# Group norm and depthwise 7x7 convolution on eight cores: loads of x ahead of stores, and group statistics shared one convolution earlier

## What was changed

The loads of two more chunks, (2, 2) and (3, 0), are asked for ahead of the store that stood in front of them. In step 4 of the first group GpSimd makes the rest's low part ahead of its second add. For groups three and four (the diff's g is 1 and 2 when their statistics are shared) VectorE closes the statistics ahead of step 6's add, TensorE sums them ahead of step 7's convolution and no longer behind it, and the scale and shift follow ahead of step 7's add. From the second group on ScalarE writes the copy of the rest (`rest_copy`) behind `high`.

```diff
+    REST_LOW_FIRST = (4,)
-    LOADED_AHEAD_OF_STORE = ((3, 1), (3, 2))
+    LOADED_AHEAD_OF_STORE = ((2, 2), (3, 0), (3, 1), (3, 2))
+        def share_early(g):
+            return 0 < g < GROUPS - 1
...  GpSimd, steps
+                        if n in REST_LOW_FIRST:
+                            rest_low(g2, i2 // CHUNK)
                         pool.wait_ge(y_ready, n + 1)
...
-                    if there and i2 % CHUNK == 0:
+                    if there and i2 % CHUNK == 0 and n not in REST_LOW_FIRST:
                         rest_low(g2, i2 // CHUNK)
...  ScalarE, steps
-                    if i == SCALE_AT and not last_group(g):
+                    if i == SCALE_AT and g == 0:
                         standard_deviation(g + 1)
                     g2, i2, there = later(g, i, 4)
-                    if there and i2 % CHUNK == 0 and i2:
+                    if g == 0 and i2 % CHUNK == 0 and i2:
                         rest_copy(g2, i2 // CHUNK)
                     g2, i2, there = later(g, i, 3)
                     if there:
                         high(g2, i2)
                     g2, i2, there = later(g, i, 4)
-                    if there and i2 == 0:
-                        rest_copy(g2, 0)
+                    if there and i2 % CHUNK == 0 and (g > 0 or i2 == 0):
+                        rest_copy(g2, i2 // CHUNK)
+                    if i == TRIPLE_AT and share_early(g):
+                        standard_deviation(g + 1)
...  VectorE, steps
+                def gather_triples(g, i):
+                    take_pieces(g, i)
+                    aggregate(g + 1, NCH - 1)
+                    spread_triples(g + 1)
                 for i in range(CG):
-                    if i == SCALE_AT and not last_group(g):
+                    if i == SCALE_AT and g == 0:
                         variance(g + 1)
+                    if i == TRIPLE_AT and share_early(g):
+                        gather_triples(g, i)
                     if g * CG + i not in TAKEN:
                         add_first_half(g, i)
-                    if i == SCALE_AT and not last_group(g):
+                    if i == TRIPLE_AT and share_early(g):
+                        variance(g + 1)
+                        low(g, i + 2)
+                        reciprocal(g + 1)
+                        scale_and_shift(g + 1)
+                        continue
+                    if i == SCALE_AT and g == 0:
                         reciprocal(g + 1)
                         scale_and_shift(g + 1)
...
-                    if i == TRIPLE_AT and not last_group(g):
-                        aggregate(g + 1, NCH - 1)
-                        spread_triples(g + 1)
+                    if i == TRIPLE_AT and g == 0:
+                        gather_triples(g, i)
                         low(g, i + 2)
+                    else:
+                        take_pieces(g, i)
...  TensorE, convolve
                     if h == 0:
                         wait_first_half_free(pe, n)
+                        if i == SCALE_AT and share_early(g):
+                            pe.wait_ge(mean_ready, g + 2)
...  TensorE, steps
+                    if i == SCALE_AT and share_early(g):
+                        wait_first_half_free(pe, g * CG + i)
+                        share_triples(g + 1, False)
                     convolve(g, i)
-                    if i == SCALE_AT and not last_group(g):
+                    if i == SCALE_AT and g == 0:
                         share_triples(g + 1, False)
```

More of the change, by code:

```diff
@@ L983, in steps, with take_pieces @@
                 pieces = [(g + 1, p) for p in range(behind, NSTAT)] + [(g + 2, p) for p in range(N_EARLY[g])]
+                def take_pieces(g, i):
+                    at = sum(STAT_COUNTS[g][:i])
+                    for of, p in pieces[at:at + STAT_COUNTS[g][i]]:
+                        statistics(of, p)
+                        if p >= PER and p % PER == 0:
+                            aggregate(of, p // PER - 1)
+                def gather_triples(g, i):
+                    take_pieces(g, i)
+                    aggregate(g + 1, NCH - 1)
+                    spread_triples(g + 1)
                 for i in range(CG):
-                    if i == SCALE_AT and not last_group(g):
+                    if i == SCALE_AT and g == 0:
                         variance(g + 1)
+                    if i == TRIPLE_AT and share_early(g):
+                        gather_triples(g, i)
                     if g * CG + i not in TAKEN:
                         add_first_half(g, i)
-                    if i == SCALE_AT and not last_group(g):
+                    if i == TRIPLE_AT and share_early(g):
[5 more added lines that the diff above has]
+                    if i == SCALE_AT and g == 0:
                         reciprocal(g + 1)
```

## The program it belongs to

```python
def _gn(v, G=32, eps=1e-5):
    g = v.reshape(B_, G, C_ // G, H_, W_)
    m = jnp.mean(g, axis=(2, 3, 4), keepdims=True)
    s = jnp.var(g, axis=(2, 3, 4), keepdims=True)
    return ((g - m) / jnp.sqrt(s + eps)).reshape(v.shape)
...
out = dwconv(x, w77, 3, 3) + dwconv(x, w53, 2, 1) + dwconv(x, w35, 1, 2) + dwconv(dwconv(x, w7w, 0, 3), w7h, 3, 0) + dwconv(dwconv(x, w5w, 0, 2), w5h, 2, 0) + bias
...
x = x + _L0_conv_ref(_gn(x), ...)
```

## Baseline

| | before |
|---|---|
| time, median of 3 runs | 187.29 us (185.93 to 187.88) |
| the profiled execution's own time | 185.69 us |
| its span, slowest core (all cores) | 183.7 us (182.6 to 183.7) |
| TensorE matmul, busy | 162.5 us (88%) |
| VectorE, busy | 150.5 us (82%) |
| GpSimd, busy | 151.0 us (82%) |
| ScalarE, busy | 146.0 us (79%) |
| chain that ended last, by engine | TensorE 57%, DMA 18%, VectorE 14%, SyncE's queue 6% |
| bytes moved by DMA | 47.85 MB, mean 260 GB/s |

### Its profile

The page is one execution under the profiler, slowest core; times in us unless marked ns, Lnnn a source line. Parts: engine busy times, 40 slices in busy tenths (PEclk is TensorE's granted clock), DMA queues, the critical chain, the costliest instruction groups (busy, mean ns, idle before and its releaser), DMA issues.

```text
span 183.7 us, 5082 instructions; the slowest of 8 cores (182.6 to 183.7 us)
## 1 busy us (share of the span) xinstructions
PE 162.5 (88%) x1940; PEld 153.7 (84%) x1940; DVE 150.5 (82%) x263; ACT 146.0 (79%) x188; POOL 151.0 (82%) x208
## 2 busy tenths in 40 slices
PE   0096979989897899999998999999989999999991
PEld 0042769879896899999998999999989999999990
DVE  6788755899799999999899999999994757575752
ACT  6840288999997799799977987999869879999630
POOL 7899938958999899997969899979597999875440
PEclk9999999999999999999999999999999999999999
DMA  5999999999999999988999589999989548080485
GB/s 138 229 294 355 286 204 316 365 280 301 339 311 289 345 325 203 361 189 240 348 234 374 125 241 271 390 346 277 230 334 300 89 150 263 31 330 10 176 321 206
DMA packets 16779, 47.85 MB, mean 260 GB/s; under 512 B 2462, under 2 KB 3915, under 8 KB 16756
## 3 DMA queue, kind: packets, MB, share of 16 engines
q1 hardware_dynamic: 14097, 43.12, 72.0%
q0 software_dynamic: 1152, 2.77, 9.8%
q10 hardware_dynamic: 1507, 1.64, 2.8%
HBM read 28.05 MB, written 19.47 MB: 259 GB/s over the span
## 4 chain that ended last, share of the span: by engine, by line
PE 57%; DMA 18%; DVE 14%; SPq 6%; issue 2%; ACT 1%; ACTq 1%; DVEq 0%
PE cps L1057 25%; PE tps L1024 18%; DMA xin<-in_x_dram 15%; PE cps L1068 12%; DVE xL L904 5%; SPq L412 4%; DMA bias_strip<-bstrip 3%; DVE bns L850 3%; DVE xin L912 2%; PE tps L1021 1%; PE cps L1061 1%; DVE bns L859 1%; ACT rstrip L760 1%; DVE tmp L893 1%; DVE spread L873 1%
## 5 line engine op out<-in xcount | busy, mean ns | idle before, releaser
L1057 PE MATMUL cps<-band,xT 122*128 122x168 f16 (+1 forms) x864 | 76.2, 232 | 0.7 <-ACT y L730 0.5
L708 ACT ACTIVATE xT<-tps 120x1280 f16<-120x1280 f32 x47 | 58.1, 1237 | 11.6 <-PE tps L1021 11.6
L628 POOL TENSOR_TENSOR xin<-xin,y 128x490 f32<-128x490 f32 x47 | 53.4, 1135 | 14.6 <-DVE xin L912 13.4
L904 DVE TENSOR_TENSOR xL<-tps,xT 120x1152 f16<-120x1152 f32 x47 | 63.2, 1345 | 1.8 <-ACT xT L708 1.8
L1057 PEld LDWEIGHTS cps<-band,xT 122*128 122x128 f16 x864 | 62.5, 97 | 2.0 <-issue 1.0
L1024 PE MATMUL tps<-ident,z 128*120 128x128 f32 x432 | 55.1, 273 | 4.6 <-DVE xL L904 3.2
L1024 PEld LDWEIGHTS tps<-ident,z 128*120 128x120 f32 x432 | 46.7, 137 | 5.7 <-issue 4.6
L700 ACT ACTIVATE z<-xin,norm 128x720 f32<-128x720 f32 x48 | 47.8, 997 | 0.1
L1068 PE MATMUL cps<-band,xL 122*128 122x168 f16 (+1 forms) x432 | 45.9, 232 | 0.0
L912 DVE SCALAR_TENSOR_TENSOR xin<-cps,chan,xin 128x378 f32<-128x378 f32 (+1 forms) x44 | 26.7, 608 | 18.1 <-PE cps L1068 17.7
L850 DVE BATCH_NORM_STATS2 bns<-xin 128x6 f32<-128x448 f32 x63 | 36.1, 610 | 1.0 <-DMA xin<-in_x_dram 1.0
(11 more groups left out here) (91 smaller groups left out, 105.3 us busy)
## 6 DMA issues: line engine op xcount, KB each, us to landing
out_dram<-xin SPq DMA_DIRECT2D x47, 392.0 KB, 11.9
xin<-in_x_dram SPq DMA_DIRECT2D x18, 560.0 KB, 14.9
xin<-in_x_dram SPq DMA_DIRECT2D x18, 476.0 KB, 14.8
xin<-in_x_dram SPq DMA_DIRECT2D x12, 392.0 KB, 9.3
band<-taps_strip POOLq DMA_DIRECT2D x24, 112.5 KB, 7.9
rband<-rest_strip ACTq DMA_DIRECT2D x9, 105.0 KB
out_dram<-xin ACTq DMA_DIRECT2D x1, 392.0 KB, 2.8
rband<-rest_strip SPq DMA_DIRECT2D x3, 105.0 KB
```

The source lines that it names most:

```text
L628: nc.gpsimd.tensor_tensor(xs, xs, y[:, i % 2, :].rearrange("p (r w) -> p r w", w=WIDTHS[1]), ALU.add).then_inc(sum_done, 1)
L708: nc.scalar.activation(xT[0:KP, i % 3, :], tps[0:KP, i % 2, 0:(NT + 1) * P], ACT.Copy).then_inc(hi_ready, 1)
L904: nc.vector.tensor_tensor(xL[0:KP, i % 3, :], tps[0:KP, i % 2, 0:NT * P], xT[0:KP, i % 3, 0:NT * P], ALU.subtract).then_inc(lo_ready, 1)
L1057: nc.tensor.matmul(dst[:, :, col:col + cols], xT[0:KB, i % 3, t * P:(t + 1) * P], mats[part][:, :, off:off + cols], start=(t, part) == (sp ...
```

## Timing with the edit

The edit cost 1.2% of the run time.

The changed kernel takes 189.38 us (median; 188.29 to 191.94) against 186.76 us before (four runs each): a ratio of 1.0124, 95% interval 1.0068 to 1.0180. It is slower by about 1.2%, where 187.0 us and no real change had been forecast. A ratio here goes by the runs within 1.5% of their kernel's fastest, so that one of the four runs after, 191.94 us, is in the median and not in the ratio.

What follows compares the result with a forecast made beforehand. TensorE was to set the pace from 61 us, 2.99 us a step, except at step 7 of groups sharing statistics. Gains of 0.2 to 0.4 us in all; forecast 187.0 us, likely 185.4 to 188.2, in effect unchanged.

Steps and rivals of the forecast that it cites:

- delays stores which no one waits for: SyncE's queue of loads and stores: moving the later loads of x ahead only delays stores, and nothing waits for those stores.
- the later loads of x made VectorE wait nowhere after the first group: VectorE in the kernel before: after its wait for a load until 49.95 us, later loads of x cause it no wait.
- The early sharing: Around step 6's add: closing early fills VectorE's 0.58 us wait, against 0.34 us for the sum and 0.1 for hand-overs.
- the strongest way to a slower kernel: Later rest copy holds GpSimd's low part: TensorE waits 0.49 us in each of six chunks, 2.9 us together, giving 190.2 us.
- step 7 of the groups that share statistics: The only place from 61 us on where VectorE holds TensorE up: its next transposes wait there for the low part.
- The first group: TensorE's 0.72 us wait for the rest's low part goes, but nothing is won: VectorE works without a gap after a load.

## Looking back

### Why the prediction was wrong

**The main cause.** The changed kernel is 1.2% slower because one load of x comes too late for the statistics: the third chunk of the last group. SyncE issues loads and stores in one order, and a load into a buffer waits there until the store out of that buffer has landed (its bytes are written). With one more load ahead of the first store, that store had landed at 78.1 us instead of 70.0 on the core that was slowest after; with the next load, which waits for that landing, ahead of the second store, the second store went out at 81.7 us instead of 61.2. The last chunk was then asked for at 114.0 us instead of 104.2 and arrived at 125.0, while VectorE was ready for it at 121.1. With the old order of loads and stores in the changed kernel the time was 186.3 us (ratio to the kernel before 0.9978, interval 0.9941 to 1.0015), and no core waited for that chunk. With one of the two loads ahead the ratio was 1.0020 (the first chunk of the last group) or 0.9974 (the third chunk of the group before it), so most of the loss needs both.

**The step that failed: moving loads of x ahead "delays stores which no one waits for".** By this the prediction put the price of the two moved loads at nothing. But loads behind these stores wait for them. Three of the last group's loads stand in the queue behind a wait for the landing of a store, 29.5 us of waiting on one core before and 39.5 after. The prediction followed the delay to the stores and not one step further.

**How much room there was.** That the later loads of x made VectorE wait nowhere after the first group was read on the slowest core. On two others VectorE already waited in the kernel before, 0.62 us for one late chunk and 0.48 us for the very chunk that is late after. So on single cores the room was gone. On the six cores where that chunk was asked for 4.1 to 9.8 us later than before, VectorE waited 0.70 to 3.91 us for it; the differences give an estimate of 2 to 6 us of room, which was too little. As the time is that of the slowest of eight cores, one late core is enough: the two cores without late loads took 181.8 and 182.2 us while the slowest took 187.2.

**The early sharing, forecast to gain 0.1 to 0.2 us per group.** This is the sum of the group statistics taken ahead of step 7's convolution, with VectorE's closing ahead of step 6's add. The forecast sized it in group two, where VectorE had 0.58 us of wait to fill, and doubled it. By itself it gained 0.15 us there, as forecast, but lost 0.38 us in group three, where VectorE has no wait in front of that add: one more piece of statistics and the closing only make the add 1.0 us later, and TensorE waits 0.66 us for it. Alone it made the kernel slower: 1.0063 (1.0029 to 1.0097), of which the steps account for 0.23 us of about 1.2. In the whole change group two did not gain either (7.32 us for the two steps against 7.29). The traces point to why: there TensorE no longer loses 0.7 us in group two's first step, around which VectorE, with the sharing alone, had stood idle for 0.65 to 0.68 us. VectorE now works without a wait up to step 6's add, and starts it 0.88 us behind the step's transposes, where it was 0.68 with the sharing alone. No run tried this by itself. A late load also costs more with the early sum: on the five cores with the shorter late loads TensorE waited 1.25 us for that add in group three, and the step took 4.82 to 4.83 us instead of the 4.23 to 4.24 of the two cores without one.

**The later copy of the rest, named as the strongest way to a slower kernel.** It is the part that helps. With the copy of the last columns' tile moved behind the high part and nothing else changed, TensorE's first step of group two fell from about 3.68 us to 2.99, and those of groups three and four from 3.20 to 2.99, since the copy no longer holds up ScalarE while it waits for GpSimd. The prediction had TensorE held up only at step 7 of the groups that share statistics, and left these three steps out. Alone the move gave 0.9968 (0.9931 to 1.0006), not clear of no change: in its profiled run the five cores without a late load took 181.3 to 181.9 us, and one that waited 2.36 us for a load took 183.9. The prediction looked at who waits for the copy, GpSimd, and not at what the copy itself waits for: in the kernel before ScalarE stood idle in front of group two's copy for 1.46 to 1.50 us on seven cores, and for 1.02 us on the eighth, the one whose rows were read.

**The first group, forecast to gain nothing.** There GpSimd makes the rest's low part earlier, which was to end a wait of TensorE without a gain. This held: steps 6 and 7 took 7.77 us on core 4 before and 7.74 after. TensorE's wait of 0.73 us for GpSimd went, and 0.46 us for ScalarE and 0.08 us more for VectorE came.

### What to carry to other kernels

Where loads and stores share one issuing queue and a load waits for a store, follow a moved issue along the whole chain of store, landing and next load, to the first consumer of the last load, and set its arrival beside the time that the consumer is ready. Two moves that cost little one by one can be costly together, when one delays a landing and the other puts independent work behind that landing. Read the waits on all cores, not the slowest alone: where the time is a maximum over cores, the core with the least room on its loads sets what a delay costs.

### What the hardware showed beside it

On the core that was slowest after, core 4, TensorE stood idle for 2.90 us behind the late load, and then its granted clock fell. The windows of that core after (stretch, its length, busy time of PE, PEld, DVE, ACT and POOL with instructions, granted clock, DMA share, GB/s):

```profile
124.00:127.00 3.00, 0.10 (x2) 0.07 (x2) 2.00 (x6) 1.99 (x4) 0.04 (x1) 1.00 1.03 399
127.00:128.00 1.00, 1.00 (x12) 0.82 (x12) 1.00 (x1) 0.00 (x0) 1.00 (x1) 0.80 1.05 383
128.00:129.00 1.00, 0.86 (x6) 0.74 (x5) 1.00 (x3) 0.00 (x0) 1.00 (x3) 0.50 1.09 301
129.00:130.00 1.00, 1.00 (x6) 1.00 (x5) 1.00 (x3) 0.00 (x0) 0.96 (x3) 0.50 1.09 216
130.00:131.00 1.00, 1.00 (x9) 1.00 (x8) 1.00 (x2) 0.42 (x1) 1.00 (x2) 0.50 1.08 179
131.00:132.00 1.00, 1.00 (x17) 1.00 (x16) 1.00 (x3) 0.84 (x2) 1.00 (x2) 0.99 0.97 169
```

From 128 to 131 us it is 0.50, the lower of its levels (1.2 of 2.4 GHz). Nine transposes took 2.15 us instead of 1.15, and the step 4.32 us instead of 2.99. So the late load cost this core 3.58 us in the step where TensorE stood (with the beginning of the slow clock in it), and 1.33 us more in the next. The chunk before it, late by 1.70 us, had cost 0.56 us, and 0.72 us came back in the two steps around the sum (6.94 us instead of 7.66 on the cores without a late load). Together that is 4.75 us, of the 5.0 and 5.4 us by which this core's span exceeds those of the two cores without late loads. On core 5, where TensorE stood 1.09 us at the same place, the clock stayed at 1.00.
